# A retention layer with gated feed-forward on eight cores: transposes of x and of the keys moved from TensorE to DMA transfers, and one more step in the retention pipeline

## The chip, the cores and the metric

The kernel runs on the eight cores of one Trainium2 chip, each with its own engines: TensorE (PE), VectorE (DVE), ScalarE (ACT), GpSimd (POOL) and SyncE (SP), and sixteen DMA engines that serve the queues of all of them. Every core works on four of the 32 sequences and none talks to another. The metric is device time in microseconds of the slowest core, and the number compared is the median over runs.

## What is computed

Cut to what matters, with C = 1024 channels, 16 heads of 64 and T = 2048 tokens a sequence:

```python
xn = layernorm(x)
q, k, v = xn @ wq.T, xn @ wk.T, xn @ wv.T            # by head
scores = einsum('bhid,bhjd->bhij', q, k) * D          # D[i,j] = gamma_h ** (i-j), causal
y = einsum('bhij,bhjd->bhid', scores, v)
y = (y - mean) * rsqrt(var + eps)                     # over positions and channels of a head
ret = (y * gn_w + gn_b) @ wo.T
h = silu(xn @ w_gate.T / 127) * (xn @ w_up.T / 127)   # int32 weights, 3072 hidden
out = x + ret + h @ w_down.T / 127
```

## The kernel before

A core takes its four sequences one after the other. A sequence is cut into four chunks of 512 tokens (`n` counts chunks over all sequences, 0 to 15, `NCH` is 4, `s` the sequence, `c` the chunk in it). For each sequence there is first the **retention part** over its four chunks and then the **feed-forward part** over the same four.

*The retention part.* A chunk has eight values groups (`values`, L386) and then steps `k`, one for each of the eight pairs of heads. A step projects Q and K of pair `k` (two groups of eight 128x512 matmuls, `project`), turns the keys of pair `k-1` so that tokens lie on partitions (`turn_k`, L411: a group of four 128x128 matmuls against `ident`; ScalarE copies it to `ktm` in `evict_t`, L626), and does the small matmuls of earlier pairs: `scores` (K against Q), `sums` (turned keys times values, from which VectorE's `advance`, L754, carries the running state `W`), `inter` (Q against the state `Sb` that ScalarE writes in `state`, L631) and `intra` (masked scores times values). VectorE evicts Q, K and scores with their decay factors (`evict_q`, `evict_k`, `evict_s`), and takes statistics of y (`y_stats`) after ScalarE has copied it (`evict_y`). Steps 8 and 9 finish the last pairs. In them TensorE also does four values groups of the next chunk, or the gate and up groups 0 and 1 of the feed-forward part.

*The feed-forward part.* For each chunk come 24 pairs of gate and up groups (`expand`, L474; `fm` counts them), with Silu on ScalarE and the product on VectorE, and then two halves of the down-projection and output projection (`contract`, L485: 32 x 4 matmuls of 128x512 each). In the second half stand, at the places `XT_AT`, eight groups of four 128x128 matmuls that turn x of the same chunk of the next sequence (`turn_x`, L376; copied out by `evict_x`, L610). x is loaded by ScalarE's queue (`load_x`), has its statistics on VectorE (`ln_stats`, `ln_scale`) and is normalized to bf16 in `xm` on ScalarE (`normalize`, L599). In the first sequence x is turned in the steps of the retention part instead.

*PSUM.* `plan_groups` walks the order of TensorE's groups once, gives each a bank of a turn of three, and notes which eviction frees it. The order itself is written out by hand in each engine's program, and semaphores tie them.

*Weights.* They arrive as float32 or int32. GpSimd's queue converts them on the way: the 12 retention units `w_a` straight into the ring `ring` of 14 buffers, then the 24 gate-up units and 16 down units from memory into `s_w`, a bf16 copy in memory. The SP queue writes the 12 retention units back from the ring to `s_w` (L276), and then loads every later unit from `s_w` into the ring (`load`, L296), each when the unit 14 before it is released. Load 14 (`f == 2`) waits for all twelve write-backs. `X0_BEFORE_GU` says before which gate-up conversion GpSimd issues which x tile of the first sequence; tile `t` waits for `normalize(t-6)`. The constants (masks, decays) are seven loads on SP, counted in `d_c1`.

## Time and profile before

| what | us |
|---|---|
| median of 3 runs | 3169.85 |
| the three runs | 3164.14, 3169.85, 3700.04 |
| the profiled execution, its own time | 3161.43 |
| its span on the slowest core (core 4) | 3159.9 |
| spans of the eight cores | 3154.5 to 3159.9 |
| TensorE busy in that span | 3072.2 (97%) |
| VectorE, ScalarE, GpSimd busy | 1033.9, 800.4, 66.6 |

The table is read from the profile of one execution. The span runs from the first to the last instruction of a core; the execution's own time is a little longer. Matmuls overlap, so the distance from one start to the next is what a matmul costs, and not its duration. The granted clock of TensorE is 0.995 on average on core 4, where 1.00 is 2.4 GHz.

### The profile page before, as it was taken

Reading aid. Unit: us, or ns where it says so; the run is one execution under the profiler, and the core shown is the slowest. Engines: PE = TensorE matmul, PEld = TensorE weight load, DVE = VectorE, ACT = ScalarE, POOL = GpSimd, SP = SyncE. Lnnn points to the kernel's source line nnn. Section 1 sums busy time; section 2 is a strip of 40 time slices with the busy share of each in tenths; the row PEclk is TensorE's granted clock in tenths of the full one; section 3 lists DMA queues with packets and bytes.
Section 4 is the critical chain, followed back from the end, with each engine's and each line's share of the span. In section 5 each row is a group of like instructions: output and inputs, shape, how many; then the busy total and the mean of one; then the engine's idle time right before and its main releaser. Section 6 shows DMA issues by size and latency. Waiting matters only on the chain.

```text
span 3159.9 us, 49092 instructions; the slowest of 8 cores (3154.5 to 3159.9 us)
## 1 busy us (share of the span) xinstructions
PE 3072.2 (97%) x17580; PEld 1471.2 (47%) x17928; DVE 1033.9 (33%) x2186; ACT 800.4 (25%) x1318; POOL 66.6 (2%) x132
## 2 busy tenths in 40 slices
PE   4899999999999999999999999999999999999999
PEld 2444444444455444444445544444445554444444
DVE  2754212212165522222226642222124562111121
ACT  3553211121244311212224331121113442010010
POOL 2200000000000000000000000000000000000000
PEclk8999999999999999999999999999999999999999
DMA  9999665555500456566530145665652025556462
GB/s 180 166 152 171 219 215 180 200 179 203 177 1 11 172 179 205 175 206 200 187 133 1 57 165 174 206 200 192 221 166 75 1 83 177 181 175 206 154 207 87
DMA packets 131832, 493.09 MB, mean 156 GB/s; under 512 B 15760, under 2 KB 16016, under 8 KB 130960
## 3 DMA queue, kind: packets, MB, share of 16 engines
q1 hardware_dynamic: 110736, 397.64, 37.8%
q0 software_dynamic: 13952, 67.12, 10.6%
q10 hardware_dynamic: 6912, 25.17, 2.6%
q8 instruction: 155, 2.54, 0.3%
q14 instruction: 77, 0.63, 0.1%
HBM read 477.28 MB, written 60.82 MB: 170 GB/s over the span
## 4 chain that ended last, share of the span: by engine, by line
PE 96%; issue 2%; DMA 1%; ACT 0%; DVE 0%; SPq 0%; POOL 0%; DVEq 0%; ACTq 0%; POOLq 0%
PE pb L481 41%; PE pb L504 27%; PE pb L407 14%; PE pb L395 7%; PE pb L440 1%; PE pb L453 1%; PE pb L465 1%; PE pb L415 1%; PE pb L426 1%; PE pb L527 1%; PE pb L381 1%; DMA sb_avg<-avg 1%; DMA sb_ring<-w_a 0%; DVE sb_h L792 0%; ACT L657 0%
## 5 line engine op out<-in xcount | busy, mean ns | idle before, releaser
L481 PE MATMUL pb<-sb_xnT,sb_ring 128*128 128x512 bf16 x6016 | 1325.7, 379 | 6.9 <-issue 0.2
L481 PEld LDWEIGHTS pb<-sb_xnT,sb_ring 128*128 128x128 bf16 x6144 | 600.4, 98 | 722.6 <-issue 2.2
L504 PE MATMUL pb<-sb_ring,sb_h 128*128 128x512 bf16 x2910 | 653.7, 379 | 3.5
L792 DVE SCALAR_TENSOR_TENSOR sb_h<-pb,sb_silu 128x512 bf16<-128x512 f32 x384 | 265.6, 692 | 985.6 <-PE pb L481 948.5
L657 ACT ACTIVATE sb_silu<-pb 128x512 bf16<-128x512 f32 x384 | 229.3, 597 | 1182.0 <-PE pb L481 1181.7
L407 PE MATMUL pb<-sb_xnT,sb_ring 128*128 128x512 bf16 x1951 | 472.1, 382 | 12.9 <-issue 9.3
L504 PEld LDWEIGHTS pb<-sb_ring,sb_h 128*128 128x128 bf16 x2976 | 288.2, 98 | 334.1
L407 PEld LDWEIGHTS pb<-sb_xnT,sb_ring 128*128 128x128 bf16 x2048 | 188.6, 98 | 208.0 <-issue 9.6
L850 DVE TENSOR_TENSOR sb_xr<-pb,sb_xr 128x512 f32<-128x512 f32 x128 | 79.7, 683 | 591.1 <-PE pb L504 567.4
L395 PE MATMUL pb<-sb_ring,sb_xnT 128*128 128x512 bf16 x989 | 230.7, 385 | 20.7 <-ACT sb_h L623 15.8
L504 PE MATMUL pb<-sb_ring,sb_yT 128*128 128x512 bf16 x972 | 221.9, 379 | 1.1
L776 DVE TENSOR_TENSOR sb_h<-pb,sb_mask 128x512 bf16<-128x512 f32 x256 | 163.9, 682 | 0.4 <-issue 0.4
L613 ACT ACTIVATE sb_xnT<-pb 128x512 bf16<-128x512 f32 x128 | 76.0, 597 | 342.0 <-PE pb L381 342.0
L395 PEld LDWEIGHTS pb<-sb_ring,sb_xnT 128*128 128x128 bf16 x1024 | 97.8, 99 | 133.8 <-issue 24.2
L768 DVE SCALAR_TENSOR_TENSOR sb_W<-sb_W,sb_g,pb 128x64 f32<-128x64 f32 x480 | 133.5, 278 | 72.0 <-PE pb L453 39.1
L639 ACT ACTIVATE sb_Sb<-sb_W,sb_g 64x256 bf16<-64x256 f32 x256 | 129.3, 505 | 94.7 <-DVE sb_W L768 93.1
L743 DVE TENSOR_TENSOR sb_h<-pb,sb_qdec 128x512 bf16<-128x512 f32 x128 | 87.5, 683 | 191.3 <-PE pb L407 191.1
L504 PEld LDWEIGHTS pb<-sb_ring,sb_yT 128*128 128x128 bf16 x992 | 96.1, 98 | 111.4
L648 ACT ACTIVATE sb_yT<-pb 128x512 bf16<-128x512 f32 x128 | 76.2, 595 | 192.6 <-PE pb L465 191.5
L750 DVE TENSOR_TENSOR sb_h<-pb,sb_kdec 128x512 bf16<-128x512 f32 x128 | 88.1, 689 | 68.8 <-PE pb L407 68.7
L605 ACT ACTIVATE sb_xm<-sb_xl,sb_lnst 128x1024 bf16<-128x1024 f32 x54 | 66.9, 1240 | 141.8 <-DVE sb_lnst L736 141.7
L629 ACT ACTIVATE sb_h<-pb 128x512 bf16<-128x512 f32 x128 | 76.3, 596 | 74.1 <-PE pb L415 71.8
(64 smaller groups left out, 1037.8 us busy)
## 6 DMA issues: line engine op xcount, KB each, us to landing
sb_ring<-s_w SPq DMA_DIRECT2D x676, 512.0 KB, 3.5
sb_xr<-x SPq DMA_DIRECT2D x64, 512.0 KB, 7.9
out<-sb_xr POOLq DMA_DIRECT2D x60, 512.0 KB, 7.2
sb_xl<-x ACTq DMA_DIRECT2D x48, 512.0 KB, 3.9
s_w<-w_gu POOLq DMA_DIRECT2D x24, 512.0 KB, 65.4
sb_ring<-w_a POOLq DMA_DIRECT2D x12, 512.0 KB, 33.7
s_w<-sb_ring SPq DMA_DIRECT2D x12, 512.0 KB, 72.6
s_w<-w_dn POOLq DMA_DIRECT2D x12, 512.0 KB, 112.2
```

The lines of the kernel that those rows point to most:

```text
L395: mm = e.matmul(out[:], xn_tile(n, kc, 128 * mt, 128 * (mt + 1)), ring[u % R][:, 512 * (kc % 4):512 * (kc % 4 + 1)], start=kc == 0, stop=k ...
L407: mm = e.matmul(out[:], ring[u % R][:, o + 128 * kc:o + 128 * (kc + 1)], xn_tile(n, kc, 0, 512), start=kc == 0, stop=kc == 7)
L481: mm = e.matmul(out[:], ring[u % R][:, o + 128 * kc:o + 128 * (kc + 1)], xn_tile(n, kc, 0, 512), start=kc == 0, stop=kc == 7)
L504: mm = e.matmul(pb[banks[mt]][:], rows[:, 128 * mt:128 * (mt + 1)], ring[u % R][:, 512 * (kk % 4):512 * (kk % 4 + 1)], start=kk == 0, stop ...
L639: i = e.activation(four(Sb[r, :])[:, :, 64 * hh:64 * hh + 64], four(W[r, 256 * k:256 * (k + 1)]), AF.Copy, scale=g128[r, k:k + 1])
L657: e.activation(silu2[:, 512 * (fm % 2):512 * (fm % 2 + 1)], pb[g.bank][:], AF.Silu, scale=INV127).then_inc(a_ev, 1)
L743: e.tensor_mul(four(qs[k % 3]), four(pb[g.bank][:]), each_of_four(qdec[:, 128 * k:128 * (k + 1)], 128),).then_inc(v_ev, 1)
L750: e.tensor_mul(four(ks[k % 2]), four(pb[g.bank][:]), each_of_four(kdec[:, 128 * k:128 * (k + 1)], 128),).then_inc(v_ev, 1)
L768: e.scalar_tensor_tensor(W[:, to:to + 64], W[:, o + 64 * j:o + 64 * (j + 1)], g128[:, k:k + 1], pb[7][:, 64 * j:64 * (j + 1)], ALU.mult, A ...
L776: e.tensor_mul(four(ss[k % 2][:, 512 * hh:512 * (hh + 1)]), four(pb[3 + hh][:]), each_of_four(mask[:], 128)).then_inc(v_s, 1)
L792: e.scalar_tensor_tensor(h[:, 512 * fm:512 * (fm + 1)], pb[g.bank][:], INV127 * INV127, silu2[:, 512 * (fm % 2):512 * (fm % 2 + 1)], ALU.m ...
L850: e.tensor_add(xs, pb[banks[mt]][:], xs).then_inc(v_o, 1)
```

## The change

- x of sequences 2 to 4 is turned by DMA transfers that ScalarE issues (`turn_by_dma`), 48 of them, one for a tile of 128 tokens, right behind its normalizing. `turn_x`, `evict_x` and `XT_AT` go for these chunks. `values` waits for the transfer.
- The keys of sequences 2 to 4 are turned by DMA transfers too (`turn_k_by_dma`), 96 of them, one for a pair of heads, at the head of the next step in ScalarE's program. `sums` waits for them. The first sequence keeps its matmuls for both.
- A chunk has eleven steps instead of ten: `sums`, `state`, `advance`, `inter`, `intra` and `evict_y` of a pair come a step later, with a third or fourth buffer for Q, K, turned keys and scores. Two values groups ahead of a chunk instead of four, and three gate-up pairs instead of two, lie in the last steps.
- In the first sequence the first four x tiles are staged so that the statistics of a tile come before the scale of the one before it; ScalarE's wait for the constants moves from ahead of the values to step 2; x tiles stand earlier among the gate-up conversions; the twelve write-backs wait for gate-up units 8 to 11 and go in rising order.

The core of the diff:

```diff
-XT_AT = tuple(6 + 3 * i for i in range(8))
-X0_BEFORE_GU = {4: 8, 6: 9, 8: 10, 10: 11, 14: 12, 16: 13, 18: 14, 20: 15}
+X0_BEFORE_GU = {1: 8, 2: 9, 3: 10, 5: 11, 8: 12, 10: 13, 12: 14, 14: 15}
@@ value_order: values groups that stand ahead of a chunk's steps
-    return range(0 if n % NCH == 0 else 4, 8)
+    return range(0 if n % NCH == 0 else 6, 8)
@@ buffers
-        qs = [h[:, 7168 + 512 * i:7168 + 512 * (i + 1)] for i in range(3)]
-        ks = [h[:, 8704 + 512 * i:8704 + 512 * (i + 1)] for i in range(2)]
-        ktm = h[:, 9728:10240]
-        ss = [h[:, 10240 + 1024 * i:10240 + 1024 * (i + 1)] for i in range(2)]
+        qs = [h[:, 4096 + 512 * i:4096 + 512 * (i + 1)] for i in range(4)]
+        ks = [h[:, 6144 + 512 * i:6144 + 512 * (i + 1)] for i in range(3)]
+        ktm = [h[:, 7680 + 512 * i:7680 + 512 * (i + 1)] for i in range(3)]
+        ss = [h[:, 9216 + 1024 * i:9216 + 1024 * (i + 1)] for i in range(3)]
@@ sync_program
-            for a in reversed(range(NA)):
+            e.wait_ge(d_gu[2], 64)
+            for a in range(NA):
                 e.wait_ge(d_first[a], 16)
                 e.dma_start(out=s_w[a], in_=ring[a][:]).then_inc(d_wb, 16)
@@ tensor_program: values, sums
-                if ch == 0:
+                if ch == 0 and s == 0:
                     e.wait_ge(a_ev, table[("XT", n, mt, 1)].rank)
+                elif ch == 0:
+                    e.wait_ge(d_xt[mt], 16 * (n - NCH + 1))
...
-                e.wait_ge(a_ev, table[("T", n, k)].rank)
+                if n < NCH:
+                    e.wait_ge(a_ev, table[("T", n, k)].rank)
+                else:
+                    e.wait_ge(d_kt[k % 3], 16 * turned_by_dma(n, k))
@@ tensor_program: contract
-                    if ch == 1 and kk in XT_AT and n + NCH < NSEQ * NCH:
-                        i = XT_AT.index(kk)
-                        turn_x(n + NCH, i // 2, i % 2)
@@ tensor_program: the steps
-                    for k in range(10):
+                    for k in range(11):
                         if k < 8:
                             project("Q", n, k)
-                            if k > 0:
-                                turn_k(n, k - 1)
+                        elif c + 1 < NCH:
+                            values(n + 1, 2 * k - 16)
+                        else:
+                            expand("G", NCH * s, k - 8)
+                        if s == 0 and 1 <= k <= 8:
+                            turn_k(n, k - 1)
+                        if k < 8:
                             project("K", n, k)
...
-                        if k >= 2:
-                            inter(n, k - 2)
+                        if k >= 3:
+                            inter(n, k - 3)
                         if 1 <= k < 9:
                             scores(n, k - 1)
-                            sums(n, k - 1)
-                        if k >= 2:
-                            intra(n, k - 2)
+                        if 2 <= k < 10:
+                            sums(n, k - 2)
+                        if k >= 3:
+                            intra(n, k - 3)
@@ scalar_program
+            def turn_by_dma(t):
+                n, mt = t // 4, t % 4
+                e.wait_ge(p_grp, table[("U", n - NCH, NFM - 1)].index + 1)
+                e.wait_ge(a_ln, t + 1)
+                e.dma_start_transpose(
+                    out=xnT[:, 4096 * (n % NCH):4096 * (n % NCH + 1)].rearrange(
+                        "p (k t) -> p k t", k=8)[:, :, 128 * mt:128 * (mt + 1)],
+                    in_=xm[mt][:]).then_inc(d_xt[mt], 16)
...
+            def turn_k_by_dma(n, k):
+                e.wait_ge(v_ev, table[("K", n, k)].rank)
+                e.dma_start_transpose(out=four(ktm[k % 3]),
+                                      in_=ks[k % 3]).then_inc(d_kt[k % 3], 16)
...
-            for t in range(4):
-                root(t)
-                normalize(t)
-                evict_x(0, t, 0)
-                evict_x(0, t, 1)
+            for t in range(5):
+                if t < 4:
+                    root(t)
+                    normalize(t)
+                if t > 0:
+                    evict_x(0, t - 1, 0)
+                    evict_x(0, t - 1, 1)
             e.wait_ge(v_zero, 1)
-            e.wait_ge(d_c1, 16 * 7)
...
-                    for k in range(10):
+                    for k in range(11):
+                        if s > 0 and 1 <= k <= 8:
+                            turn_k_by_dma(n, k - 1)
+                        if k >= 4:
+                            evict_y(n, k - 4)
+                        if n == 0 and k == 2:
+                            e.wait_ge(d_c1, 16 * 7)
                         if k >= 3:
-                            evict_y(n, k - 3)
-                        if k >= 2:
-                            state(n, k - 2)
+                            state(n, k - 3)
...
                         for t in range(4 * (n + NCH), 4 * (n + NCH) + 4):
                             root(t)
                             normalize(t)
-                        for mt in range(4):
-                            evict_x(n + NCH, mt, 0)
-                            evict_x(n + NCH, mt, 1)
+                            turn_by_dma(t)
@@ vector_program: the steps
-                    for k in range(10):
-                        if k >= 2:
+                    for k in range(11):
+                        if k >= 3:
                             for j in range(3):
-                                advance(n, k - 2, j)
+                                advance(n, k - 3, j)
+                        if 2 <= k < 10:
                             evict_s(n, k - 2)
...
-                        if k >= 2:
-                            advance(n, k - 2, 3)
                         if k >= 3:
-                            y_stats(n, k - 3)
+                            advance(n, k - 3, 3)
+                        if k >= 4:
+                            y_stats(n, k - 4)
```

The first place is TensorE's queue in a middle step of the first chunk of the second sequence; L407 are the projections, L415 the turn of the keys, L426, L440, L453 and L465 are inter, scores, sums and intra. Before:

```order
L407 MATMUL pb<-sb_xnT,sb_ring 128x512 x8
L415 MATMUL pb<-sb_ident,sb_h 128x128 x4
L407 MATMUL pb<-sb_xnT,sb_ring 128x512 x8
L426 MATMUL pb<-sb_h,sb_Sb 128x128 x4
L440 MATMUL pb<-sb_h 128x128 x8
L453 MATMUL pb<-sb_h 64x64 x8
L465 MATMUL pb<-sb_h 64x128 x8
```

The same step of the changed kernel, where L410 are the projections and L429, L444, L460 and L473 are inter, scores, sums and intra:

```order
L410 MATMUL pb<-sb_xnT,sb_ring 128x512 x16
L429 MATMUL pb<-sb_h,sb_Sb 128x128 x4
L444 MATMUL pb<-sb_h 128x128 x8
L460 MATMUL pb<-sb_h 64x64 x8
L473 MATMUL pb<-sb_h 64x128 x8
```

The four 128x128 matmuls between the two projections are gone, and the sums (L460) belong to an earlier pair than the scores beside them.

The second place is ScalarE's queue in the same chunk, with L648 the eviction of y, L639 the state and L629 the eviction of the turned keys. Before:

```order
L648 ACTIVATE sb_yT<-pb 128x512
L639 ACTIVATE sb_Sb<-sb_W,sb_g 64x4x64 x2
L629 ACTIVATE sb_h<-pb 128x512
L648 ACTIVATE sb_yT<-pb 128x512
L639 ACTIVATE sb_Sb<-sb_W,sb_g 64x4x64 x2
L629 ACTIVATE sb_h<-pb 128x512
```

In the changed kernel L651 is the transfer that turns the keys, L671 the eviction of y and L662 the state:

```order
L651 DMA_TRANSPOSE sb_h<-sb_h 128x4x128
L671 ACTIVATE sb_yT<-pb 128x512
L662 ACTIVATE sb_Sb<-sb_W,sb_g 64x4x64 x2
L651 DMA_TRANSPOSE sb_h<-sb_h 128x4x128
L671 ACTIVATE sb_yT<-pb 128x512
L662 ACTIVATE sb_Sb<-sb_W,sb_g 64x4x64 x2
```

The eviction behind the state is replaced by an issue ahead of y.

The third place is the SP queue at the start, with what each entry waits for: the last write-backs and the first loads of gate-up units. Before:

```order
L276 DMA s_w<-sb_ring 128x2048 [waits d_first2]
L276 DMA s_w<-sb_ring 128x2048 [waits d_first1]
L276 DMA s_w<-sb_ring 128x2048 [waits d_first0]
L296 DMA sb_ring<-s_w 128x2048 [waits d_gu0]
L296 DMA sb_ring<-s_w 128x2048
L296 DMA sb_ring<-s_w 128x2048 [waits d_wb,p_grp]
```

In the changed kernel, the first write-backs (the other nine follow, and behind them the same three loads):

```order
L273 DMA sb_gnb<-gnb 128x8
L273 DMA sb_avg<-avg 128x128
L277 DMA s_w<-sb_ring 128x2048 [waits d_gu2,d_first0]
L277 DMA s_w<-sb_ring 128x2048 [waits d_first1]
L277 DMA s_w<-sb_ring 128x2048 [waits d_first2]
```

The write-backs and all loads behind them now stand behind `d_gu2`, the third set of four gate-up conversions.

## Rows read from the trace of the kernel before

**Rows 1.** The page's chain of waits: shares of the span by engine.

```profile
PE 96%; issue 2%; DMA 1%; ACT 0%; DVE 0%; SPq 0%; POOL 0%; DVEq 0%; ACTq 0%; POOLq 0%
```

**Rows 2.** Stretches of core 4: length, busy time and count by engine, PEclk, DMA, GB/s.

```profile
0.00:79.00 79.00, 39.37 (x253) 20.09 (x259) 23.68 (x57) 24.67 (x40) 17.46 (x37) 0.89 0.98 180
...
316.00:395.00 79.00, 78.63 (x362) 35.92 (x368) 22.57 (x51) 18.67 (x27) 0.00 (x0) 1.00 0.66 219
851.00:908.00 57.00, 56.42 (x453) 29.09 (x460) 33.12 (x72) 21.89 (x39) 2.13 (x4) 1.00 0.13 47
```

**Rows 3.** TensorE in order of time in a down-projection: start, length, what.

```profile
828.36 0.39 PE L381 MATMUL pb<-sb_ident,sb_xm 128*128 128x128 bf16 x4
828.58 2.75 PE L504 MATMUL pb<-sb_ring,sb_h 128*128 128x512 bf16 x12
831.17 0.39 PE L381 MATMUL pb<-sb_ident,sb_xm 128*128 128x128 bf16 x4
```

**Rows 4.** TensorE in order of time in the second sequence's retention part.

```profile
879.88 0.39 PE L415 MATMUL pb<-sb_ident,sb_h 128*128 128x128 bf16 x4
880.11 1.89 PE L407 MATMUL pb<-sb_xnT,sb_ring 128*128 128x512 bf16 x8
...
884.69 0.39 PE L415 MATMUL pb<-sb_ident,sb_h 128*128 128x128 bf16 x4
```

**Rows 5.** Groups of instructions by line: count, busy us, mean ns, idle before.

```profile
L381 PE MATMUL pb<-sb_ident,sb_xm 128*128 128x128 bf16 x512 | 50.4, 224 | 22.0 <-ACT sb_xm L605 21.5 <-DVE sb_h L743 0.4
L415 PE MATMUL pb<-sb_ident,sb_h 128*128 128x128 bf16 x512 | 50.0, 220 | 0.0
```

**Rows 6.** ScalarE and VectorE in order of time in one step.

```profile
883.12 0.60 ACT L648 ACTIVATE sb_yT<-pb 128x512 bf16<-128x512 f32 x1 [2.11 <-PE pb L465]
...
884.17 1.02 ACT L639 ACTIVATE sb_Sb<-sb_W,sb_g 64x256 bf16<-64x256 f32 x2 [0.45 <-DVE sb_W L768]
...
885.74 0.27 DVE L768 SCALAR_TENSOR_TENSOR sb_W<-sb_W,sb_g,pb 128x64 f32<-128x64 f32 x1
885.93 0.68 DVE L785 BATCH_NORM_STATS2 sb_gst<-sb_yT 128x6 f32<-128x512 bf16 x1
...
886.91 0.69 DVE L750 TENSOR_TENSOR sb_h<-pb,sb_kdec 128x512 bf16<-128x512 f32 x1 [0.30 <-PE pb L407]
```

**Rows 7.** ScalarE's own DMA issues: ns minimum, median, maximum.

```profile
L590 ACTq DMA_DIRECT2D sb_xl<-x x48: 334/334/383, 215.8 to 2349.2; - x48
```

**Rows 8.** The page's DMA issues, those of ScalarE: count, size, median us to landing.

```profile
sb_xl<-x ACTq DMA_DIRECT2D x48, 512.0 KB, 3.9
```

**Rows 9.** All engines in order of time around the constants' arrival.

```profile
46.55 1.57 ACT L623 ACTIVATE sb_h<-pb 128x512 bf16<-128x512 f32 x3 [20.28 <-DMA sb_avg<-avg]
47.39 10.60 PE L395 MATMUL pb<-sb_ring,sb_xnT 128*128 128x512 bf16 x40 [15.81 <-ACT sb_h L623]
...
63.01 0.39 PE L415 MATMUL pb<-sb_ident,sb_h 128*128 128x128 bf16 x4
```

**Rows 10.** The SP queue in order of time: start, time over all issues, what.

```profile
64.89 42.22 SPq L276 DMA_DIRECT2D s_w<-sb_ring  x12
```

**Rows 11.** TensorE where the first sequence's feed-forward part begins.

```profile
285.85 1.90 PE L481 MATMUL pb<-sb_xnT,sb_ring 128*128 128x512 bf16 x8
...
299.04 1.24 PE L481 MATMUL pb<-sb_xnT,sb_ring 128*128 128x512 bf16 x5 [0.16 <-issue]
```

**Rows 12.** DMA issues between 145 and 146 us: count, size, us to landing.

```profile
s_w<-w_o POOLq DMA_DIRECT2D x2, 512.0 KB, 151.6
```

**Rows 13.** DMA queues, 195 to 244 us: packets, MB, share of 16 engines.

```profile
q0 software_dynamic: 292, 4.78, 85.5%
q1 hardware_dynamic: 262, 0.94, 8.4%
q10 hardware_dynamic: 130, 0.53, 4.5%
```

**Rows 14.** DMA queues, 300 to 340 us, the same columns.

```profile
q1 hardware_dynamic: 3504, 12.76, 97.7%
```

95 lines of the change are left out of this document (45 added, 50 removed).

## The prediction

> **What bounds the kernel now.** I read the chain of waits first: 96% of it is TensorE, 2% issue, 1% DMA [rows 1]. So time is won by taking work off TensorE or by filling its few holes. The table of stretches shows where the holes are: in the first 79 us TensorE is busy for 39.4 of them at a granted clock of 0.89, from 316 us on for 78.6 of 79 at 1.00 [rows 2]. The same rows give a second resource: the DMA engines' share is 0.98 at the start, 0.66 from 316 us and only 0.13 in the retention part of the second sequence. Two bounds, then: TensorE everywhere, and at the start the DMA engines, which turn the weights to bf16.
>
> **The TensorE work that goes.** A transposed half block of x is one group of four 128x128 matmuls. In the down-projection such a group starts at 828.36, the next matmul at 828.58 [rows 3]: the reader is to take the distance of starts, 0.22 us, and not the 0.39 us of its length, since matmuls overlap. Check by the whole: from one group to the next are 2.81 us, in which 12 matmuls of 128x512 lie; a run of 12 such starts spans 831.17 - 828.58 = 2.59 us, 0.216 each, and 0.22 remains. The keys' group costs the same: it starts at 879.88, and the next projection at 880.11 [rows 4]. By line each kind has 512 matmuls, 128 groups [rows 5]. The change leaves the first sequence's groups (16 chunks, 4 stay) and drops 12 x 8 = 96 groups of x and 96 of keys. Sum: 192 x 0.22 = 42.2 us. TensorE is the bound where they stand, so all of it should come off, if nothing else becomes late. The evictions that go with them (0.60 us on ScalarE each) lay beside TensorE and are worth nothing.
>
> **The extra step of the pipeline** adds no work: two more values groups, or one more pair of gate and up, are done inside it and left out elsewhere. Scores stand one step behind the projections as before, the sums of keys times values move a step back, and state, inter and intra with them. Cost nothing; the third buffers of keys and scores cover it.
>
> **What the keys' transfer puts in ScalarE's queue.** This is the unknown. The transfer for pair k-1 is issued at the head of step k, waits for the keys' eviction, and behind it in ScalarE's queue stand the eviction of y and the state, for which TensorE (inter) and VectorE (the fourth advance) wait. In the step of before [rows 6] ScalarE has 0.60 for y and 1.02 for the state, then VectorE the fourth advance 0.27, y's statistics 0.68, and the keys' eviction 0.69, after which the next transfer may go. With D for the time that the issue holds ScalarE, this ring takes D + 0.60 + 1.02 + 0.27 + 0.68 + 0.69 = D + 3.3 us a step. TensorE's step is 884.69 - 879.88 = 4.81 us [rows 4], less 0.22 is 4.59. So D is hidden up to 1.3 us, the sum's value, and behind that each of 8 steps in 12 chunks costs D - 1.3, less about 1 us a chunk that the light steps (values only) absorb. No row has a transposing transfer. Bound from below: ScalarE's plain issues take 0.33 us [rows 7]. From above: the twelve write-backs on the SP queue, issued against a full DMA system, took 42.22 us, 3.5 each [rows 10]. I take D to lie under 1.3, nearer to the first row: the DMA share is 0.13 there [rows 2] and ScalarE's own queue is empty, while the 3.5 were paid against a full one. Cost: 0. At 1.6: (8 x 0.3 - 1) x 12 = 17. At 3.5: (8 x 2.2 - 1) x 12 = 199.
>
> The Trainium skill ("DMA: Bandwidth & Descriptors", the part on fast generation in "Why a DMA increments its semaphore by 16 and not by 1") gives 262,144 sequencer cycles for 8,192 tiles of a transpose from SBUF to SBUF on earlier generations, 32 a tile. The instruction carries tiles of 16x128, so 32 of them: as an estimate from that page 1,024 cycles at 1.2 GHz, 0.85 us, and 1.2 with a plain issue added; for x twice the tiles, about 2 us. By that page the sum stays as it is. No run here shows it yet.
>
> **Landing of the transfers.** Keys issued at the head of step k are read in step k+1's sums, some 9 us later (two steps less the wait for the eviction). A 512 KB load on ScalarE's queue lands in 3.9 us (median) [rows 8], so 128 KB should, at a DMA share of 0.13. x has a chunk's whole down-projection of 56 us (two times 128 x 0.216) at the least: four tiles of 1.24 us of normalizing and perhaps 2 us of issue. Both hidden. If cover failed for x, the bill would be the wait at the next sequence's first values group.
>
> **The start.** ScalarE now waits for the constants at 46.55 after 20.28 us [rows 9], with TensorE idle for 15.81 behind it. The wait moves behind the value evictions; TensorE can do all values and the projections Q0, K0, Q1 before it needs VectorE, which still waits for the constants. The first key transpose, now at 63.01, could then be at 46.4 + 0.69 + 1.6 + 0.69 + 0.1 = 49.5: 13.5 us earlier, and the pair of gate and up that starts at 285.85 [rows 11] at 272.3.
>
> But the DMA system sets the next date. The last converted weight, issued at 145 to 146 us, lands 151.6 later, at 297 [rows 12]. While such conversions are queued, the two kinds of queue take turns packet by packet: 292 packets of 16.4 KB of GpSimd's against 262 + 130 of 3.6 to 4.1 KB [rows 13]. A conversion (512 KB written) is 32 of those; a 512 KB SP transfer is 128 or more, so SP gets one transfer through per four conversions. Once the conversions are out, SP moves 3504 packets in 40 us [rows 14], 1.55 us a transfer. The change holds the twelve write-backs, before issued from 64.89 [rows 10], until the twelfth gate-up unit has been converted, by my count near 130 us. Behind that moment stand 28 conversions and two x tiles, 28 x 32 + 272 = 1168 packets; SP gets as many, 8.6 of its 12 write-backs. The other 3.4 (5 us) and the loads of the first two gate-up units stand in the same queue behind them. Conversions end earlier by the 1250 SP packets not mixed in, each 0.084 x 49 x 16 / 262 = 0.25 engine-us: up to 19 us, so between 278 and 297. Gate-up unit 0 is then in SBUF between 285 and 303, not at 272.3: TensorE stands 12 us or more, and the restart is at a lower clock (the rows of the start show 0.89). From unit 0 to fm 3 are three steps of 4.6 us and 1.7 us of slow clock: 300.5 to 318, against 302.5 (299.04 [rows 11] and one pair of 3.46). I take 302.5, because the work in front of that date is the same set in both kernels and the DMA engines are full in both. The start gives 0, between -2 and +16.
>
> **The sum.** Profiled execution 3161.43, of which the span is 3159.9. 3161.4 - 42.2 + 0 + 0 = 3119.2. The three timed runs are 3164, 3170 and 3700, the lower ones 3 to 8 us above the profiled one; I add 2.7 and forecast **3122 us**, 0.985 of the median.
>
> **The rivals.**
> 1. *ScalarE's issue becomes the ring of the step*, D between 1.6 and 2.6: +17 to +113, 3139 to 3235. For it: y, state and the fourth advance stand in one line behind the issue, and the row has only 1.3 us of room. Against it: 0.33 us of a plain issue. Chance 0.14.
> 2. *Slower than before*: the same ring with D from 2.6 on. At 2.6 the loss is (8 x 1.3 - 1) x 12 = 113, which puts it at 3235, past +2%; at 3.5 us it is 3320. The place is the head of steps 1 to 8 in sequences 2 to 4. Chance 0.09.
> 3. *The start's gain is kept.* Were the SP queue not to lose its turns (the write-backs through by 250 us), all 13.5 us would stay: 3122 - 13.5 = 3108, and up to 3105 with less waiting of the first x tiles, whose steps on VectorE and ScalarE now overlap. For it: the x tiles come earlier in GpSimd's queue, and SP is silent up to 130 us. Against it: the packets of rows 13. Chance 0.13.
> 4. *The forecast case*, 3109 to 3139, which includes the start's loss of up to 16. Chance 0.64.
>
> That the change does not do what it says is excluded by the built order, which has 144 transposing transfers.
>
> **How the numbers follow.** 2% of 3169.85 is 63 us (about what a measurement of this kernel can tell from no change): faster means below 3106.4, which needs 21 us beyond the transposes. About half of rival 3 reaches that with luck elsewhere: 0.08, and 0.03 for a gain that I have not seen. Slower is rival 2 and the end of rival 1: 0.10. The rest, 0.79, is within 2%. The range of 8 in 10 takes in the forecast case, rival 3 but for its luckiest part, and the first third of rival 1 (D up to 1.9, where the ring costs 12 x (8 x 0.6 - 1) = 46): 3102 to 3166.
>
> **What would show it.** In the profile after: 128 matmuls of each transpose kind, in the first sequence alone; a step of 4.59 us in the second sequence between starts of the same matmul; TensorE's span between two attention parts shorter by 14.1 us a sequence. Against me: ScalarE's rows show the transposing issue at more than 1.3 us and the step is longer than 4.6; at the start, TensorE idle in front of the first gate group for 12 us or more supports the DMA date, no idle there supports rival 3. What would make the forecast wrong altogether: a transposing transfer that lands later than 9 us, so that the sums wait on it.

## The result

The changed kernel takes 3150.9 to 3153.2 us, the one before 3161.9 to 3172.7 in the same session (four of seven runs each): ratio 0.9953, 95% interval 0.9933 to 0.9972. That is 0.5% faster where 1.5% was forecast. It is inside my range, but two thirds of the expected gain is gone. In some executions of any kernel here one half of the chip runs at a lower clock, and all times, ratios and landmarks (below) leave those out.

The slowest core of the profiled execution is core 1 (span 3151.7 us). Its page and tables, beside [rows 1, 2, 5]:

The chain of waits of the changed kernel:

```profile
PE 90%; issue 2%; DVE 2%; DMA 2%; ACTq 1%; ACT 1%; another core or an unknown queue 1%; SPq 0%; DVEq 0%; POOL 0%; POOLq 0%
```

The stretches of core 1, with the columns of [rows 2], and last the stretch from 237 us of the kernel before (core 4):

```profile
0.00:79.00 79.00, 55.25 (x384) 27.38 (x386) 35.44 (x81) 32.10 (x53) 18.59 (x39) 0.96 0.99 191
237.00:316.00 79.00, 52.34 (x424) 26.07 (x421) 34.32 (x85) 21.27 (x37) 0.00 (x0) 0.85 0.95 194
316.00:395.00 79.00, 79.00 (x369) 36.02 (x368) 21.17 (x44) 17.96 (x27) 0.00 (x0) 1.00 0.68 205
859.00:916.00 57.00, 56.91 (x444) 27.60 (x442) 32.67 (x71) 19.09 (x35) 0.00 (x0) 1.00 0.16 48
...
237.00:316.00 79.00, 73.34 (x529) 36.46 (x537) 38.46 (x90) 26.77 (x47) 0.00 (x0) 0.96 0.96 171
```

The two transposes by line:

```profile
L418 PE MATMUL pb<-sb_ident,sb_h 128*128 128x128 bf16 x128 | 13.6, 232 | 8.4 <-DVE sb_h L772 5.3 <-issue 3.0
L382 PE MATMUL pb<-sb_ident,sb_xm 128*128 128x128 bf16 x128 | 13.8, 239 | 19.5 <-ACT sb_xm L612 17.9 <-DVE sb_h L765 1.5
```

The transposes are gone as planned: 128 matmuls of each kind where 512 were. TensorE's share of the chain fell from 96% to 90%, and what came in is DVE (2%) and ACTq (1%), with DMA at 2% where it was 1%. The first 79 us are much fuller (55.3 us busy, before 39.4), but the stretch from 237 us has only 52.3 busy at a clock of 0.85, before 73.3 at 0.96. So the start's gain was handed back a little later.

**Where the time went, by landmarks.** The trace has a mark that is easy to find: the one small matmul with `avg` (group-norm's averaging, fm 6 of each sequence's first chunk). From it to the next sequence's first values matmul lies the rest of the feed-forward part; from there to the next mark lies the retention part with seven pairs of gate and up. Cutting all eight cores there gives

| | first averaging matmul: lowest, median, highest core | feed-forward, us | retention, us: lowest, mean, highest (8 cores, 3 sequences) |
|---|---|---|---|
| before | 310.8, 312.9, 316.1 | 535.64, all alike | 235.0, 234.98, 235.1 |
| changed | 321.6, 324.7, 325.9 | 528.50, all alike | 230.8, 233.91, 241.2 |

On the changed kernel's core 1 these marks are

```profile
325.95 0.29 PE L579 MATMUL pb<-sb_gsm,sb_avg 128*128 128x16 f32 x2
...
854.44 1.89 PE L398 MATMUL pb<-sb_ring,sb_xnT 128*128 128x512 bf16 x8
...
1091.29 0.29 PE L579 MATMUL pb<-sb_gsm,sb_avg 128*128 128x16 f32 x2
```

854.44 - 325.95 = 528.49, and 1091.29 - 854.44 = 236.85. The feed-forward part is 7.14 us shorter per sequence, 21.4 in three: x's transfers brought all that was forecast (96 x 0.22 = 21.1). The start lost 11.8 us where 0 was forecast. The retention part should have become 7.04 shorter, 227.9, and the same on all cores; it is 233.9 on average, it scatters by 10 us, and the slowest core of each run pays its own sum. So 18 us are missing there on average, 24.7 on core 1 (708.4 in three parts). The slowest core of either kernel closes the account: from core 4 before to core 1 now the mark is 9.9 us later, three feed-forward parts are 21.4 shorter, three retention parts 3.4 longer (705.0 against 708.4), and what is left behind the last mark is the same (531.8). That is 8.2 us off the span where 42.2 were forecast.

### The profile page after: what moved, and what is told of

Read it like the earlier page. It is cut to its first block, busy times and chain, and to the rows that moved or that the text cites. A ratio compares the mean times of both kernels' runs of the same rounds, so it can differ in the third digit from the quotient of the medians.

```text
span 3151.7 us, 47601 instructions; the slowest of 8 cores (3134.6 to 3151.7 us)
## 1 busy us (share of the span) xinstructions
PE 3065.5 (97%) x17160; PEld 1427.5 (45%) x17160; DVE 1036.2 (33%) x2186; ACT 687.6 (22%) x1126; POOL 66.7 (2%) x132
## 4 chain that ended last, share of the span: by engine, by line
PE 90%; issue 2%; DVE 2%; DMA 2%; ACTq 1%; ACT 1%; another core or an unknown queue 1%; SPq 0%; DVEq 0%; POOL 0%; POOLq 0%
PE pb L489 42%; PE pb L512 27%; PE pb L410 10%; PE pb L398 6%; ACTq L651 1%; ACT sb_Sb L662 1%; PE pb L532 1%; PE pb L444 1%; DMA sb_avg<-avg 1%; DVE sb_h L772 1%; PE pb L460 1%; PE pb L473 1%; PE pb L429 1%; DMA sb_h<-sb_h 1%
## 5 line engine op out<-in xcount | busy, mean ns | idle before, releaser
L489 PE MATMUL pb<-sb_xnT,sb_ring 128*128 128x512 bf16 x6144 | 1333.8, 379 | 19.4 <-DMA sb_ring<-s_w 19.4
L410 PE MATMUL pb<-sb_xnT,sb_ring 128*128 128x512 bf16 x2048 | 476.7, 386 | 3.6 <-issue 3.6
L410 PEld LDWEIGHTS pb<-sb_xnT,sb_ring 128*128 128x128 bf16 x2048 | 193.8, 99 | 234.9 <-issue 19.5
L398 PE MATMUL pb<-sb_ring,sb_xnT 128*128 128x512 bf16 x1024 | 234.6, 384 | 0.0
L662 ACT ACTIVATE sb_Sb<-sb_W,sb_g 64x256 bf16<-64x256 f32 x256 | 129.9, 507 | 184.4 <-DVE sb_W L790 181.1
L671 ACT ACTIVATE sb_yT<-pb 128x512 bf16<-128x512 f32 x128 | 76.4, 597 | 244.5 <-issue 192.4
L807 DVE BATCH_NORM_STATS2 sb_gst<-sb_yT 128x6 f32<-128x512 bf16 x128 | 86.9, 682 | 20.3 <-ACT sb_yT L671 20.3
L748 DVE BATCH_NORM_STATS2 sb_lnst<-sb_xl 128x6 f32<-128x512 f32 x54 | 37.0, 685 | 171.3 <-DMA sb_xl<-x 171.3
```

Of the source, the lines that this page charges most:

```text
L398: mm = e.matmul(out[:], xn_tile(n, kc, 128 * mt, 128 * (mt + 1)), ring[u % R][:, 512 * (kc % 4):512 * (kc % 4 + 1)], start=kc == 0, stop=k ...
L410: mm = e.matmul(out[:], ring[u % R][:, o + 128 * kc:o + 128 * (kc + 1)], xn_tile(n, kc, 0, 512), start=kc == 0, stop=kc == 7)
L489: mm = e.matmul(out[:], ring[u % R][:, o + 128 * kc:o + 128 * (kc + 1)], xn_tile(n, kc, 0, 512), start=kc == 0, stop=kc == 7)
L662: i = e.activation(four(Sb[r, :])[:, :, 64 * hh:64 * hh + 64], four(W[r, 256 * k:256 * (k + 1)]), AF.Copy, scale=g128[r, k:k + 1])
L807: e.bn_stats(gst[:, 24 * k + 6 * c:24 * k + 6 * (c + 1)], yT[:, o:o + 512]).then_inc(v_gc, 1)
```

## Where the waits are in the changed kernel

**The start.** TensorE on core 1, in order of time:

```profile
49.12 0.58 PE L418 MATMUL pb<-sb_ident,sb_h 128*128 128x128 bf16 x4 [5.30 <-DVE sb_h L772]
...
294.90 3.57 PE L489 MATMUL pb<-sb_xnT,sb_ring 128*128 128x512 bf16 x8 [19.37 <-DMA sb_ring<-s_w]
...
308.00 3.63 PE L489 MATMUL pb<-sb_xnT,sb_ring 128*128 128x512 bf16 x16
```

The SP queue there (start, time over all issues), and the DMA queues from 195 to 244 us beside [rows 13]:

```profile
129.86 62.45 SPq L277 DMA_DIRECT2D s_w<-sb_ring  x12
192.40 127.20 SPq L297 DMA_DIRECT2D sb_ring<-s_w  x19
```

```profile
q0 software_dynamic: 284, 4.62, 88.4%
q10 hardware_dynamic: 245, 0.94, 6.8%
q1 hardware_dynamic: 287, 1.04, 5.5%
```

The first key transpose stands at 49.12 (13.9 us earlier than in [rows 9]), the write-backs are issued from 129.86, and TensorE is ready for the first gate group at 275.5. Then it waits 19.37 us for unit 0, and the third gate group starts at 308.00 where [rows 11] had 299.04. The queues take turns as before: 284 packets of GpSimd's against 287 and 245. The first ring load is issued only at 192.40, behind the twelve write-backs, where in the kernel before it was issued at 107.20.

**The retention part.** The transposing issues on ScalarE's queue (ns minimum, median, maximum; then us to landing), keys first, then x:

```profile
L651 ACTq DMA_TRANSPOSE sb_h<-sb_h x96: 1189/1192/2426, 872.7 to 2590.2; - x96
...
DMA to landing us min/median/max: 2.4/2.5/10.3
```

```profile
L623 ACTq DMA_TRANSPOSE sb_xnT<-sb_xm x48: 1231/1247/3020, 391.5 to 2358.5; - x48
...
DMA to landing us min/median/max: 4.9/7.2/14.0
```

and what TensorE waited for on core 1 from 850 us to the end of the last retention part (sum, times, longest):

```profile
PE pb L460 <- DVE sb_W L785: 7.5, 6, 1.6
PE pb L460 <- DMA sb_h<-sb_h: 6.7, 2, 3.8
PE pb L429 <- ACT sb_Sb L662: 3.3, 7, 0.8
```

Here are three causes, one a row. D is 1.19 us, as the estimate from the Trainium skill ("DMA: Bandwidth & Descriptors", "Why a DMA increments its semaphore by 16 and not by 1") had it for the keys (0.85 and a plain issue); its 2 us for x are not borne out, the issue with twice the bytes takes 1.25. So the match for the keys may be chance, since the time does not grow with the tiles. The median landing, 2.5 us, is harmless; the worst ones are not. The worst core of the second sequence is core 7 (241.2 us): its ScalarE queue, its TensorE, and its DMA queues from 1030 to 1040 us:

```profile
1025.92 8.71 ACTq L651 DMA_TRANSPOSE sb_h<-sb_h  x3
```

```profile
1038.11 0.43 PE L460 MATMUL pb<-sb_vb_odd,sb_h 128*64 128x64 bf16 x8 [5.40 <-DMA sb_h<-sb_h]
```

```profile
q1 hardware_dynamic: 517, 1.86, 74.8%
q10 hardware_dynamic: 1632, 0.39, 23.4%
```

In the last chunk of a sequence the SP queue loads gate-up weights as the value and key weights come free. One keys' transfer is 544 packets of about 240 bytes (1632 are three), a ring load 128 of 4 KB, and both were in flight together. On this core the longest landing was 12.0 us (13.2 on core 4), and a first sums group waited 5.4. The experiments with held ring loads and with extra traffic test whether the one delays the other.

The third row is the ring of the prediction, on core 1:

```profile
894.00 1.20 ACTq L651 DMA_TRANSPOSE sb_h<-sb_h  x1
...
895.30 0.60 ACT L671 ACTIVATE sb_yT<-pb 128x512 bf16<-128x512 f32 x1 [3.02 <-issue]
895.92 1.03 ACT L662 ACTIVATE sb_Sb<-sb_W,sb_g 64x256 bf16<-64x256 f32 x2
...
897.12 0.28 DVE L790 SCALAR_TENSOR_TENSOR sb_W<-sb_W,sb_g,pb 128x64 f32<-128x64 f32 x1 [0.44 <-ACT sb_Sb L662]
897.32 0.69 DVE L807 BATCH_NORM_STATS2 sb_gst<-sb_yT 128x6 f32<-128x512 bf16 x1
897.92 0.67 DVE L772 TENSOR_TENSOR sb_h<-pb,sb_kdec 128x512 bf16<-128x512 f32 x1
...
898.67 1.19 ACTq L651 DMA_TRANSPOSE sb_h<-sb_h  x1
```

From issue to issue by starts: 1.30 + 0.62 + 1.20 + 0.20 + 0.60 + 0.75 = 4.67 us. I had added lengths, 1.19 + 3.3 = 4.49, without the 0.1 to 0.2 us that pass at each handover from one engine to another. TensorE's step is 4.58. The ring is 0.09 longer, so a chunk can run on the lead that the light steps gave, but an issue held up once (up to 2.4 us on this core) is never caught up within the chunk.

## The experiments

My theories. At the start: the hold on the write-backs puts ring loads behind conversions (1), and the conversions set the date in any case (1b). In the retention part: the order on VectorE in the eleventh step (2a), transfers held up by ring loads (2b), ScalarE's ring (2c). Rivals are named with each run. The values of all landmarks stand in the table at the end of this section.

**The old start.** In the changed kernel, back to the order before:

```diff
-            e.wait_ge(d_gu[2], 64)
-            for a in range(NA):
+            for a in reversed(range(NA)):
-X0_BEFORE_GU = {1: 8, 2: 9, 3: 10, 5: 11, 8: 12, 10: 13, 12: 14, 14: 15}
+X0_BEFORE_GU = {4: 8, 6: 9, 8: 10, 10: 11, 14: 12, 16: 13, 18: 14, 20: 15}
```

(and the four start tiles in line, the constants' wait ahead of the values)

> The changed kernel with the start of the one before: the write-backs of the first twelve weights not held, in reversed order, the x tiles of the first sequence at their old places among the conversions, the four tiles of the start not staggered, the wait for the constants back ahead of the values. Theory 1 (the changed start costs 11.6 us, all of it in front of the group-norm's averaging matmul of the first sequence, which moved from 313.0 to 324.7 as the median of the cores): that matmul comes back to 313, and the time falls by 11 to 12 us, 0.9916 +-0.002 of the kernel before. Rival (the eleventh step of the retention part costs the first sequence something too): the matmul stays at 317 or later and the time falls by under 8 us.

Measured: averaging matmul at 313.7 (median of the cores), ratio 0.9928 (0.9907 to 0.9948). The date is back, so the whole loss of the start is the start's; the eleventh step costs the first sequence nothing visible.

**Write-backs early**, that is the first two lines of that diff alone:

> The changed kernel, only the hold on the write-backs taken out: they are issued from about 50 us on as before, in reversed order; the x tiles and the staggered start stay. Theory 1 (the hold puts the twelve write-backs behind the conversions, where the queues take turns packet by packet, and so pushes the first gate-up loads back to 294.9 us): the first gate group starts between 272 and 283, the averaging matmul is at 302 to 313, the time falls by 12 to 22 us, 0.989 to 0.992 of the kernel before. Rival (the conversions, which are the same bytes in any order, set the date): first gate group at 290 or later, the time within 4 us of the changed kernel.

Measured: 315.2, ratio 0.9929 (0.9914 to 0.9944). TensorE of core 4:

```profile
269.58 1.90 PE L488 MATMUL pb<-sb_xnT,sb_ring 128*128 128x512 bf16 x8
...
277.48 6.49 PE L488 MATMUL pb<-sb_xnT,sb_ring 128*128 128x512 bf16 x16 [2.18 <-issue]
...
298.76 16.44 PE L488 MATMUL pb<-sb_xnT,sb_ring 128*128 128x512 bf16 x64 [9.03 <-DMA sb_ring<-s_w]
315.04 0.29 PE L578 MATMUL pb<-sb_gsm,sb_avg 128*128 128x16 f32 x2
```

Half a hit. The first gate group is at 269.58, so theory 1 holds for the hold: without it unit 0 is there in time. But the gain of 16 us against [rows 11] is lost again: 2.2 us idle ahead of the second pair, a lower clock behind it (16 matmuls in 6.49 us, where they take 3.63 at full clock), one wait of 9.0 for a ring load, and a lower clock once more. The mark is above my 302 to 313, and the old start has it at the same place. The rival, that the conversions set the date, is right about the second half. What the hold adds on top is uncertain in size. Beside this kernel, on the same chip, the one with keys by matmuls (below) has the hold and its mark at 323.6, 8.4 later. Over all four kernels with the hold the mark lies at 317.9 to 324.7, and two of them that differ only after the first sequence have 324.7 and 320.9. So the hold costs some 3 to 10 us.

**x alone by transfers**, in the kernel before (the core of the edit):

```diff
-                    if ch == 1 and kk in XT_AT and n + NCH < NSEQ * NCH:
-                        i = XT_AT.index(kk)
-                        turn_x(n + NCH, i // 2, i % 2)
                             root(t)
                             normalize(t)
+                            turn_by_dma(t)
```

> The kernel before, with x of sequences 2 to 4 alone turned by transfers; keys by matmuls, ten steps, old start. Both theories: 96 groups of 0.22 us come off TensorE in the down-projections, no wait takes their place, 21 us less than before, ratio 0.9934 +-0.001. Were the transfers of x to disturb the ring's loads or to come late for the next values, the stretch from the averaging matmul to the next sequence's values would stay above 528.5 us.

Measured: ratio 0.9936 (0.9915 to 0.9958), feed-forward 528.50, mark at 313.5, retention untouched at 234.98. This half of the change alone is worth at least about as much as the whole change (the intervals overlap), and without a side effect. The transfers land in up to 20.9 us and nobody waits.

**Keys by matmuls**, in the changed kernel (the core of the edit):

```diff
-                        if s == 0 and 1 <= k <= 8:
+                        if 1 <= k <= 8:
                             turn_k(n, k - 1)
```

> The changed kernel, with the keys of all sequences turned by matmuls again, inside the eleven steps; x by transfers and the new start stay. Theory 2 (of the 7.1 us a sequence that the keys' groups gave back, about 6 were lost to transfers landing late and to ScalarE's ring): the retention part takes 235 us a sequence, the same on all cores, against 231 to 241 now, the total is within 5 us of the changed kernel. Rival (the eleventh step itself, with the fourth advance behind the eviction of the hidden block in VectorE's queue, is what costs): the retention part takes 238 us or more, the total 9 us or more above the changed kernel.

Measured: ratio 0.9955 (0.9942 to 0.9967), retention 236.37 on every core (the changed kernel's mean is 233.91). The wait on core 3, in three sequences:

```profile
PE pb L457 <- DVE sb_W L780: 4.9, 6, 0.9
```

Two things follow. The total is the changed kernel's to the fourth digit, so its keys' transfers are worth nothing on the slowest core. And 236.37 is 1.39 above the 234.98 of ten steps: the extra step as built is not free. In steps 8 and 9 the sums wait for `advance(..., 3)`, a mere memset in the last chunk, which VectorE does behind `evict_h`. My expectation had 235 and missed that.

**Fourth advance first**, in the changed kernel:

```diff
-                        elif c + 1 == NCH:
-                            evict_h(NCH * s, k - 8)
                         if k >= 3:
                             advance(n, k - 3, 3)
+                        if k >= 8 and c + 1 == NCH:
+                            evict_h(NCH * s, k - 8)
```

> The changed kernel; in the last chunk of a sequence VectorE does the fourth advance ahead of the eviction of the hidden block, not behind it. Theory 2a (the eleventh step costs 1.4 us a sequence because the sums of steps 8 and 9 wait for that advance, two waits of together 1.6 us where the keys are turned by matmuls, 2.5 to 2.8 where by transfers): these waits go, the retention part is 1.4 to 2.5 us shorter a sequence (on the quietest cores 229.3 to 229.8 us instead of 230.8), 4 to 7 us off the total. Rival (what the sums wait for is not VectorE's order but the state on ScalarE, which the advance needs): the waits stay under the line of the advance and the retention part stays at 230.8 or more.

Measured: ratio 0.9920 (0.9892 to 0.9948). What TensorE waited for on core 3 from the second sequence on, in the changed kernel and then in this one:

```profile
PE pb L460 <- DVE sb_W L785: 7.7, 6, 1.9
...
PE pb L429 <- ACT sb_Sb L662: 3.2, 7, 0.9
PE pb L460 <- DMA sb_h<-sb_h: 1.2, 2, 0.9
```

The waits for the advance are gone, on the other cores too; all eight had them before, 7.5 to 8.2 us in three sequences. The retention part has a mean of 231.06 (-2.85) and is 229.2 and 229.4 on cores 5 and 7. Theory 2a holds. Cores 1 and 2 still have a part of 237 to 238: another cause is left, with landings up to 11.6 us.

**Ring loads held**, in the changed kernel:

```diff
                         if n == 0 and f == 2:
                             e.wait_ge(d_wb, 16 * NA)
+                        if c == 0 and s > 0 and f == 2:
+                            e.wait_ge(p_grp, table[("G", n, 0)].index + 1)
                         load(unit_gu(n, f), NA + f)
```

> The changed kernel; in sequences 2 to 4 the SP queue holds the loads of gate-up units 2 and on until the first gate group is computed (head of step 8 of the last chunk), so that eight or more loads no longer run beside the last chunk's keys. Theory 2b (small transposing packets take turns with the 4 KB packets of the ring loads, so a transfer lands up to 12 us after its issue): in the last chunk no transfer lands later than 5 us, no wait of TensorE for a keys' transfer, the retention part is 230.8 to 233 us on every core (now 230.8 to 241), and 4 to 10 us come off the slowest core. Rival (the late landings have another source, such as the neighbouring cores' traffic or ScalarE's own queue): the spread between cores stays, some parts at 236 or more. If the ring runs dry instead, the wait shows in front of the gate groups 2 to 6.

Measured: ratio 0.9928 (0.9901 to 0.9955). Landmarks are those of cores 0 to 3. The keys' transfers of core 1, against 10.3 above:

```profile
DMA to landing us min/median/max: 2.4/2.5/3.6
```

The longest landing on any core is 5.2 us (before this edit 6.5 to 13.2, by core), no wait of TensorE for a keys' transfer shows on cores 0 to 3, and the ring does not run dry. The retention parts lie between 231.1 and 234.7 with a mean of 232.67, and on the same cores of the changed kernel between 230.8 and 238.4 with a mean of 233.84. So the ring loads beside the last chunk make the transfers late, and cost 1.2 us a sequence there. The upper end of the parts is 1.7 above what I expected. What is left is above all the fourth advance (7.9 to 8.5 us of waits in three sequences on these cores), and then the state (2.7 to 5.1).

**Conversions late**, in the kernel with early write-backs:

```diff
                     f = 8 * ch + j
+                    if f >= 8:
+                        fm = (1, 3, 5, 8, 10, 13, 15, 17)[j]
+                        e.wait_ge(p_grp, table[("U", 0, fm)].index + 1)
                     e.dma_start(out=s_w[NA + NGU + f], in_=src).then_inc(d_dn[f // 4], 16)
```

> The changed kernel without the hold on the write-backs, and the last eight weight conversions (second half of the down-projection) are issued one by one during the first chunk's gate-up part, after up groups 1, 3, 5, 8, 10, 13, 15 and 17, instead of all at about 130 us. Theory 1b (with early write-backs TensorE reaches the first gate group at 270 us and then waits 9 us for a ring load, because 28 conversions still fill the DMA engines up to 295): the conversions left end near 245 us, that wait goes, the averaging matmul is at 302 to 306 us instead of 315, 9 to 12 us less than with the early write-backs alone. Rival (the wait only moves: the spread conversions starve the ring loads of the gate-up part, by turns packet by packet): the averaging matmul is early, but TensorE waits for ring loads between 300 and 400 us, and the next sequence's values start no earlier than 843 us.

Measured on core 4, TensorE, and then the DMA queues from 244 to 264 us:

```profile
279.95 13.99 PE L491 MATMUL pb<-sb_xnT,sb_ring 128*128 128x512 bf16 x64
293.78 0.29 PE L581 MATMUL pb<-sb_gsm,sb_avg 128*128 128x16 f32 x2
```

```profile
q1 hardware_dynamic: 1224, 4.45, 73.6%
q0 software_dynamic: 39, 0.39, 17.3%
```

The conversions run out near 250 us, the ring loads fill the engines behind them, and the wait is gone; so theory 1b holds. The mark is at 292.0 as the median of the cores, 23 us earlier than with early write-backs alone, twice what I expected. Of the difference on core 4 (21.3), 9.0 is the wait, 2.4 the slow clock behind it (the 64 matmuls took 13.99 here, 16.44 there), 4.6 lies ahead of the first gate group, at 264.94 here, and 2.2 and 2.9 are the idle time and the slow clock of the second pair. The spread conversions starve nobody: the feed-forward part is 528.50. The span is 3129.3 on the slowest core (core 7, whose retention parts sum to 718.2). Two runs took 3130.8 and 3116.5 us; no ratio was obtained.

**The three together** (advance first, loads held, conversions late with early write-backs):

> All three of this call in one kernel: fourth advance first, gate-up loads held in sequences 2 to 4, write-backs early with the last eight conversions spread. If the theories hold and the parts add up: start 20 us earlier than the changed kernel, 6 to 10 us off the retention parts of the slowest core, 3121 to 3128 us, ratio 0.984 to 0.987 to the kernel before. If the start's gain is lost again to the ring loads: 3140 or more.

Measured: 3104.6 us, ratio 0.9819 (0.9795 to 0.9843), mark at 293.8, retention 230.13 with 231.6 as the highest. Better than expected by 16 us, 11 of which are the start. Of the 49 us to the changed kernel, 31 are the mark (median) and 17 the retention parts of the slowest core (691.8 against 708.4). What is left on core 3 in three sequences is one row, and beside it stand the issues of the keys' transfers:

```profile
PE pb L433 <- ACT sb_Sb L666: 3.7, 8, 0.6
...
L655 ACTq DMA_TRANSPOSE sb_h<-sb_h x96: 1190/1192/2324, 839.7 to 2540.0; - x96
```

The last number is the longest issue. On all eight cores 122 of the 768 issues hold ScalarE for more than 1.3 us, up to 2.7, and 78 of the 96 chunks have at least one such issue. These 78 chunks carry 60 of the 64 us by which the steps exceed 4.58. A first or third chunk without one has every full step at 4.58. So the ring alone, at the usual issue of 1.19 us, is covered by the light steps; what costs is a long issue that the ring has no room to catch up. What makes an issue long stays open: no packet of the SP queue was in flight within 0.5 us of any of the 122.

**Keys' transfers issued by SP**, in that kernel. SP is silent there anyway:

```diff
+                            for m in range(8 * n, 8 * n + 8 * NCH):
+                                k = m % 8
+                                e.wait_ge(v_ev, table[("K", m // 8, k)].rank)
+                                e.dma_start_transpose(
+                                    out=four(ktm[k % 3]),
+                                    in_=ks[k % 3]).then_inc(d_kt[k % 3], 16)
-                            turn_k_by_dma(n, k - 1)
```

(SP first waits for x's transfers, and ScalarE's next x for the keys', so that the two queues never transpose at once.)

> The kernel with all three edits of the last call, and the keys' transfers are issued by the SP queue instead of ScalarE's (which then has y and the state at once). Theory 2c (what is left in the first chunk of a sequence, steps of 4.66 to 5.4 us instead of 4.58, is ScalarE's ring of issue, y and state, with issues of up to 2.4 us while ring loads are still queued): the waits of TensorE for the state go, every step is 4.58, the retention part is 228 us against 230.1, 6 us off the total, about 3098. Rival (the issue time in the ring costs nothing, as forecast, and the rest comes from elsewhere): the retention part stays at 230 within 0.5 us.

Measured: 3098.2 us, ratio 0.9796 (0.9767 to 0.9826), retention 227.41 on all cores in all sequences, every full step 4.58 or 4.59. From the second sequence on, TensorE of core 3 waits for no engine and no transfer any more. The issue itself is no cheaper:

```profile
L315 SPq DMA_TRANSPOSE sb_h<-sb_h x96: 1174/1176/2228, 839.9 to 2534.0; - x96
...
DMA to landing us min/median/max: 2.4/2.5/5.2
```

It stands in nobody's way, though 87 of the 768 issues are again longer than 1.3 us. Theory 2c holds: the issues in ScalarE's ring cost 230.13 - 227.41 = 2.7 us a sequence. That they are long because of ring loads, as I expected, does not hold (above). The intervals of the two ratios overlap; what tells the kernels apart is the retention part. This is the fastest version of the study.

**Extra traffic**, in the kernel with the three edits:

```diff
+                            for m in range(8 * n + 8, 8 * n + 24):
+                                e.wait_ge(v_ev, table[("K", m // 8, m % 8)].rank)
+                                for i in range(2):
+                                    e.dma_start(out=s_j[..., :, 0:2048],
+                                                in_=s_w[12 + i]).then_inc(d_j, 16)
```

> The kernel with all three edits of the last call, plus traffic that does nothing: in chunks 2 and 3 of sequences 2 to 4 the SP queue copies two 512 KB weights from memory to memory after each eviction of keys, in pieces of 4 KB. Theory 2b (the transposing transfers land late because their small packets take turns with large ones): the transfers of those chunks land at 5 us or later, the longest at 8 to 12, issues become longer than 1.5 us, the steps of chunks 2 and 3 lengthen on some cores and the retention part goes from 230 to 233 to 245 us. Rival (only the ring's loads into the same on-chip memory, or chance, made them late): retention part within 1 us of 230.1.

Measured: ratio 1.0113 (1.0062 to 1.0164), retention 245.9 to 267.6. Core 4, the keys' transfers and TensorE's first wait:

```profile
L665 ACTq DMA_TRANSPOSE sb_h<-sb_h x96: 1204/1413/2502, 835.0 to 2642.1; - x96
...
  PE pb L474: 78.4, 25
...
DMA to landing us min/median/max: 2.4/4.2/22.8
```

The direction is theory 2b's, and the size twice what I gave it: on core 4 landings of up to 22.8 us, 25 waits, 78.4 us. It shows that memory traffic of another queue alone delays the transposing transfers. It does not show that the turns of packets are the mechanism, rather than, say, the memory's own load; no run here separates these.

**The three together, keys by matmuls**, and **the three together, old start** (the diffs are those of the fourth and the first experiment, put on the kernel with the three edits):

> The kernel with all three edits of the last call, but the keys of all sequences turned by matmuls. It prices the keys' transfers when nothing disturbs them. If they then keep nearly all of their 7.04 us a sequence: the retention part takes 234.9 to 235 us, the same on all cores, 5 us more than with transfers, 14 to 15 us in all, 3119. If they keep under half: under 3112.

> The kernel with all three edits of the last call, but with the order of the x tiles, the tiles in line and the early wait for the constants as in the kernel before. It prices the new start where conversions no longer set the date. If the 13.9 us that the first key transpose came earlier are kept to the end: first averaging matmul at 302 to 307 us instead of 293.8, 10 to 14 us more in all, 3114 to 3118. If the date is set by the loads all the same: within 4 us of 3104.6.

Measured: 3119.7 us, ratio 0.9858 (0.9827 to 0.9889), retention 234.56 on all cores; and ratio 0.9863 (0.9817 to 0.9908), mark at 304.8 (298.5 to 317.4). Keys' transfers are thus worth 234.56 - 227.41 = 7.15 us a sequence when nothing disturbs them and SP issues them (forecast 7.04), and 4.4 when ScalarE does. Eleven steps with matmuls and the advance first take 234.56, against 234.98 for ten: the extra step itself costs nothing, its order on VectorE 236.37 - 234.56 = 1.8. The new start is worth 304.8 - 293.8 = 11 us when the conversions do not set the date, or 15 to 17 against the three kernels with the same start that were measured beside it, on the same chip (288.0 to 289.3).

| kernel | first averaging matmul, median | retention: mean, highest |
|---|---|---|
| old start | 313.7 | 233.64, 241.2 |
| write-backs early | 315.2 | 234.33, 242.6 |
| x only | 313.5 | 234.98, 235.0 |
| keys by matmuls | 323.6 | 236.37, 236.5 |
| fourth advance first | 317.9 | 231.06, 237.9 |
| ring loads held (cores 0 to 3) | 320.9 | 232.67, 234.7 |
| conversions late | 292.0 | 234.35, 240.4 |
| three together | 293.8 | 230.13, 231.6 |
| keys issued by SP | 288.8 | 227.41, 227.4 |
| extra traffic | 288.0 | 258.42, 267.6 |
| three, keys by matmuls | 289.3 | 234.56, 234.6 |
| three, old start | 304.8 | 230.17, 231.4 |

## Why the prediction was wrong

The forecast was 3122; the profiled execution took 3153.2. Two thirds of the gain failed to come because four costs that the prediction put at nothing were not nothing. By its own steps:

- **The TensorE work that goes**: right. 7.14 us a sequence in the feed-forward part (forecast 7.04), and 7.15 for the keys once nothing disturbs them. From one retention part to the next this should have given 14.1 a sequence; it gave 8.2.
- **The extra step, "cost nothing"**: wrong as built. I looked at buffers and not at the order on VectorE, where the added step puts the fourth advance behind `evict_h` while the next sums wait for it. With keys by matmuls this costs 1.4 us a sequence over ten steps; in the changed kernel moving the advance forward gave 2.85, 8.6 in three sequences.
- **ScalarE's queue, "D hidden up to 1.3 us, cost 0"**: the usual D was right (1.19), the room and the constancy of D were not. The ring takes 4.67 us and not 4.49, since lengths were added without the handovers, so the room was 4.58 - 3.48 = 1.1 us. That alone costs nothing that shows. But one issue in six takes 1.3 us to more than 2, and such a delay is not caught up. It costs 2.7 us a sequence, 8.2 in all.
- **Landing, "hidden"**: right for x, and for the keys' median (2.5 us of 9 allowed). Wrong in the last chunk, where the ring loads run: the DMA share of 0.13 that I read in [rows 2] is that of the first chunk, and I took it for the whole part. The sign that I named, a transfer later than 9 us, came (10.3 on core 1, 13.2 on core 4). What is left of the missing time after the two items above, 233.91 - 227.41 - 2.85 - 2.72 = 0.9 a sequence, is this; holding the loads alone gave 1.2. The slowest core pays more.
- **The start, "0, between -2 and +16"**: the mechanism is as described (issue at 129.86, a wait for unit 0 of 19.4 us, restart at a low clock), and the size fell inside its range, at +11.8 (median of the cores) or +9.9 between the slowest ones, but not at the value I took. "The same set of work stands in front of that date in both kernels", the reason for taking 0, is true of the conversions, which without the hold give 313 to 315 by either order. It leaves out that the hold puts twelve write-backs between the conversions and the first loads, though the same paragraph counts them.
- **Timed against profiled, +2.7**: 0 this time, which hid part of the miss.

Between the slowest cores the misses are 9.9 us at the start and 24.5 in the retention parts, less 0.3 that x gave beyond its forecast: 34, which is 3153.2 against 3119.2. The split of the retention part into its three causes is less firm. They act on each other, a cause taken away alone and in company has another price (1.4 or 2.85 for the order), and the last item is a remainder. They sum to 19.5 us on average and not to 18 because 227.41, what the part takes once all three are gone, lies 0.5 below my 227.9.

No single rival came true. Rival 1 (the ring) came in part, not through a D of 1.6 and more throughout but through the sixth of the issues that are long. Rival 3 (the start's gain kept) is what the kernel does once its conversions are late. That the result lies inside the range is no merit of the sum: each missing piece was small, all had the same sign, and I had set every one of them to zero.

## What to carry to other kernels

Add a ring of dependences by the distances of starts in the trace, handovers included, and not by lengths; if it comes within a few per cent of the bound engine's step, as here 4.67 against 4.58 us, it has no room for the long issues, whatever the median is. Then issue the transfer from a queue that has nothing else to do. A transposing transfer that an engine waits for must not share its time with bulk loads: look at the DMA share of each chunk where it is to run, not of one, and hold the loads back if the buffers allow it. And before an early start is made earlier, find the queue whose work sets the end of that stage: here deferring eight conversions that were not yet needed brought the mark 23 us forward, more than the whole change gained.

## What the runs showed of the hardware

- A transposing issue holds its queue's engine for 1.19 us at 128x512 and for 1.25 at 128x1024 (bf16, on-chip to on-chip), on ScalarE and on SP alike (1.18); a plain issue takes 0.33 [rows 7]. Twice the data costs next to nothing. These are the usual values: of 768 keys' issues in a run 87 to 124 take more than 1.3 us, up to 3.3 (changed kernel, three together, keys issued by SP), and 372 do with the extra traffic.
- Such a transfer of 128 KB lands in 2.4 to 2.5 us as a rule, in up to 14.0 beside ring loads (old start), in up to 22.9 beside two 512 KB copies a step. As an estimate from the rows of core 7: 517 large packets took 74.8% of 16 engines for 10 us, 0.23 engine-us each, and one of them ahead of each of 544 small packets would add 544 x 0.23 / 16 = 7.9 us, which is the size of the longer landings. The Trainium skill ("DMA: Bandwidth & Descriptors", "Queues, rings and completion order") has each DMA engine take turns between queues packet by packet. The longer landings fit that and are no proof of it.
- The date of the first averaging matmul moves by several us between kernels that are alike up to there (320.9 and 324.7 with the hold, 288.0 to 293.8 with late conversions), as medians of the cores, while the later parts repeat to 0.1 us: differences of the start want more than one execution.
